# The gate's score table is projected from unnormalised rows and corrected afterwards; the indicators and one exponential move

### What does this kernel compute?

```python
def _layernorm(x, axis=-1, eps=1e-05):
    m = jnp.mean(x, axis=axis, keepdims=True)
    v = jnp.var(x, axis=axis, keepdims=True)
    return (x - m) / jnp.sqrt(v + eps)

def _L0_gnn_ref(x, W, bias, edge_row, edge_col, edge_val):
    h = x @ W
    msgs = h[edge_col] * edge_val[:, None]
    return jax.ops.segment_sum(msgs, edge_row, num_segments=3125) + bias

def _forward(x, ...):
    h = (x_flat @ W_gat).reshape(M, HEADS, NUM_EXPERTS)
    a_src = (h * att_src).sum(-1)
    a_dst = (h * att_dst).sum(-1)
    e = jax.nn.leaky_relu(a_src[src] + a_dst[dst], negative_slope=0.2)
    ...  # softmax over the edges of each dst, agg = sum of h[src] * alpha
    scores = _layernorm(agg, ln_gamma, ln_beta).reshape(M, HEADS, NUM_EXPERTS).mean(1)
    topk_s, topk_i = jax.lax.top_k(scores, TOP_K)
    w = jax.nn.softmax(topk_s, axis=-1)
    for ei in range(NUM_EXPERTS):
        g = jnp.where(topk_i == ei, w, 0.0).sum(-1)
        hh = jax.nn.gelu(x @ W1[ei] + b1[ei], approximate=False)
        out = out + g[..., None] * (hh @ W2[ei] + b2[ei])

x = x + _L0_gnn_ref(_layernorm(x), L0_gnn_W, L0_gnn_bias, src, dst, edge_weight)
x = x + _L0_ffn_ref(_layernorm(x)[None], ...)[0]
```

### What was edited?

The projection of the table no longer waits for the normalisation. It takes the rows as they are, and each table row is put together afterwards as (raw projection) x 1/deviation + (-mean/deviation) x (column sums of the weights); those sums are made once, early, by a product with ones. For this the rows are transposed twice: raw for the table (copies out of the banks by ScalarE), and then normalised for `xT` (copies by VectorE), after the projections. Both share `xT`'s space. The statistics are no longer split in two parts, the twenty and ten unread products become twelve, and they no longer wait for the sorted edges to be taken. The 25 indicators `before` and their product are placed while the projections run. The exponential of the fifth block of columns moves from the remainder tile to the last full expert block, ahead of the copies of the last expert's rows. The remainder tile computes 53 columns in place of 128 in its first layer.

```diff
+        raw_rows = GT[:, C2 - NT:C2, :]
+        wgat_sum = sb("wgat_sum", [P, ROW])
-        LN_PARTS = (range(0, 8), range(8, NT))
-        TAKE_LAG = 2
-        WARM = 20
+        ROOT_AT = 14
+        WARM = 12
+        JOIN_AT = EX
...
# SyncE
-            sp.wait_ge(S["proj_taken_b"], NT)
+            sp.wait_ge(S["table_ready"], 1)
             sp.dma_start(gat_dram.rearrange("(t p) r -> p t r", p=P), GT[:, 0:NT, :]).then_inc(S["table_sent"], 16)
...
# ScalarE, ln_b_act
+            def copy_raw(t):
+                act.wait_ge(S["raw_T"], t + 1)
+                nc.scalar.activation(xT[:, :, t * P:(t + 1) * P], turned_b(t).rearrange("p (k n) -> p k n", k=KD), ACT.Copy
+                                     ).then_inc(S["raw_copied"], 1)
+            def take(t):
+                act.wait_ge(S["proj_mm_b"], t + 1)
+                nc.scalar.activation(raw_rows[:, t, :], projected_b(t), ACT.Copy).then_inc(S["proj_taken_b"], 1)
...
-            for n, tiles in enumerate(LN_PARTS):
-                act.wait_ge(S["var_b"], n + 1)
-                nc.scalar.activation(rstd[:, 1, tiles[0]:tiles[-1] + 1], rstd[:, 0, tiles[0]:tiles[-1] + 1], ACT.Sqrt).then_inc(S["std_b"], 1)
-                act.wait_ge(S["scale_b"], n + 1)
-                for t in tiles:
-                    apply(t)
+            for t in range(NT + 2):
+                if t < NT:
+                    copy_raw(t)
+                if t > 1:
+                    take(t - 2)
+                if t == ROOT_AT:
+                    act.wait_ge(S["var_b"], 1)
+                    nc.scalar.activation(rstd[:, 1, :], rstd[:, 0, :], ACT.Sqrt).then_inc(S["std_b"], 1)
+            act.wait_ge(S["scale_b"], 1)
+            for t in range(NT):
+                apply(t)
...
# ScalarE, experts
-            def block_act(i, first):
+            def block_act(i, first, joined=None):
                 for e in range(EX + 1):
+                    if joined is not None and e == JOIN_AT:
+                        exponentials(NBLK - 1, joined)
                     if e < EX:
                         hidden(BLK, e, (i * EX + e) * KH, (i * EX + (e - 1)) * TB)
...
-            block_act(NBLK - 1, False)
+            block_act(NBLK - 1, False, ex_e[:, :, 0:ENDS[NBLK - 2] - ENDS[NBLK - 3]])
...
-                    hidden(P, e, (NBLK * EX + e) * KH, all_before - TB if e == 0 else all_before + e - 1)
+                    hidden(N_LAST, e, (NBLK * EX + e) * KH, all_before - TB if e == 0 else all_before + e - 1)
...
-                if e == 2:
-                    exponentials(NBLK - 1, ex_e[:, :, 0:ENDS[NBLK - 2] - ENDS[NBLK - 3]])
...
# TensorE, ln_b_pe
+            for n in range(WARM):
+                last = nc.tensor.matmul(bank[7][:, 0:512], ident_h[:, :], iota16[:, :], start=True, stop=True)
+            last.then_inc(S["warm_mm"], 1)
+            pe.wait_ge(S["warm_mm"], 1)
+            pe.wait_ge(S["agg_free"], K1 + AGG)
...
             def project(t):
-                pe.wait_ge(S["xT_done"], t + 1)
+                pe.wait_ge(S["raw_copied"], t + 1)
...
             for t in range(NT + 2):
-                if t == len(LN_PARTS[0]):
-                    pe.wait_ge(S["proj_taken_b"], 4)
-                    unread_products(2, WARM // 2)
                 if t < NT:
-                    transpose(t)
+                    if t >= 4:
+                        pe.wait_ge(S["raw_copied"], t - 3)
+                    if t == 2:
+                        pe.wait_ge(S["perm_taken"], 1)
+                    transpose(t, xs[:, t, :]).then_inc(S["raw_T"], 1)
                 if t > 1:
                     project(t - 2)
+            pe.wait_ge(S["raw_copied"], NT)
+            pe.wait_ge(S["before_ready"], NT)
+            pe.wait_ge(S["proj_taken_b"], NT - 1)
+            for t in range(NT):
+                last = nc.tensor.matmul(bank[7][:, 0:1], before[:, t, :], ones16[:, :], start=(t == 0), stop=(t == NT - 1))
+            last.then_inc(S["first_mm"], 1)
+            for t in range(NT):
+                pe.wait_ge(S["xn_ready_b"], t + 1)
+                if t >= 4:
+                    pe.wait_ge(S["xT_done"], t - 3)
+                transpose(t, xn[:, t % T5, :]).then_inc(S["xn_T_b"], 1)
...
# TensorE, after the counting turns
+            pe.wait_ge(S["wgat_ready"], 1)
+            for k in range(KD):
+                last = nc.tensor.matmul(bank[2][:, 0:ROW], ones[:, :], wgat_sb[:, k, :], start=(k == 0), stop=(k == KD - 1))
+            last.then_inc(S["wgat_sum_mm"], 1)
...
# VectorE, after perm_taken
+            for t in range(NT):
                 steps.mark(V.bn_stats(stats[:, t, :], xs[:, t, :]))
...
+            steps.wait()
+            for t in range(NT):
+                steps.mark(V.bn_aggr(mv[:, t, :], stats[:, t, :]))
+            steps.wait()
+            inverse_deviation(rstd, mv[:, :, 1], "b")
...
+            steps.mark(V.tensor_tensor(rows_of, of_tile(mv[:, :, 0]), wgat_sum[:, :].unsqueeze(1).to_broadcast([P, NT, ROW]), ALU.mult))
             for t in range(NT):
                 V.tensor_scalar(before[:, t, :], iota_k[:, 0:P], float(C2), bucket[:, 4, t:t + 1], ALU.mult, ALU.is_ge
                                 ).then_inc(S["before_ready"], 1)
+            dve.wait_ge(S["proj_taken_b"], NT)
+            steps.done(V.tensor_tensor(raw_rows, raw_rows, of_tile(rstd[:, 3, :]), ALU.mult))
+            V.tensor_tensor(rows_of, rows_of, raw_rows, ALU.add).then_inc(S["table_ready"], 1)
...
+            for t in range(NT):
+                dve.wait_ge(S["xn_T_b"], t + 1)
+                V.tensor_copy(xT[:, :, t * P:(t + 1) * P], turned_b(t).rearrange("p (k n) -> p k n", k=KD)).then_inc(S["xT_done"], 1)
```

More of the change, by code:

```diff
@@ L377, in gnn_moe_kernel @@
             sums_a squares_a scale_a var_a std_a xn_ready_a xn_T_a xnT_copied_a proj_mm_a proj_taken_a
-            var_b std_b scale_b xn_ready_b xn_T_b warm_mm proj_mm_b proj_taken_b xT_done
+            var_b std_b scale_b xn_ready_b xn_T_b warm_mm raw_T raw_copied wgat_ready wgat_sum_mm table_ready proj_mm_b proj_taken_b xT_done
             hots_ready hots_used group_copied group_T_mm group_T_copied ogc_ready moved_mm
@@ L894, in ln_b_pe, with transpose @@
         def ln_b_pe(pe):
[L896 to L899, removed]
+            for n in range(WARM):
[3 more added lines that the diff above has]
+            pe.wait_ge(S["agg_free"], K1 + AGG)
+            def transpose(t, rows):
                 for k in range(KD):
-                    last = nc.tensor.transpose(turned_b(t)[:, k * P:(k + 1) * P], xn[:, t % T5, k * P:(k + 1) * P], ident[:, :])
-                last.then_inc(S["xn_T_b"], 1)
+                    last = nc.tensor.transpose(turned_b(t)[:, k * P:(k + 1) * P], rows[:, k * P:(k + 1) * P], ident[:, :])
+                return last
             def project(t):
-                pe.wait_ge(S["xT_done"], t + 1)
+                pe.wait_ge(S["raw_copied"], t + 1)
                 if t >= 4:
@@ L1084, in _ @@
             last.then_inc(S["perm_mm"], 1)
-            pe.wait_ge(S["agg_free"], K1 + AGG)
-            pe.wait_ge(S["perm_taken"], 1)
             ln_b_pe(pe)
@@ L1107, in down @@
                     last.then_inc(S["down_mm"], 1)
[L1109 to L1112, removed]
             pe.wait_ge(S["first_copied"], 1)
-            nc.tensor.matmul(bank[5][0:P - 1, 0:1], ident[:, 1:P], first_f[:, 0:1], start=True, stop=True).then_inc(S["first_mm"], 1)
+            nc.tensor.matmul(bank[6][0:P - 1, 0:1], ident[:, 1:P], first_f[:, 0:1], start=True, stop=True).then_inc(S["first_mm"], 1)
             pe.wait_ge(S["first_copied"], 2)
@@ L1131, in _ @@
                 if e < EX:
-                    up(P, e, NBLK * BLK, (NBLK * EX + e) * KH)
+                    up(N_LAST, e, NBLK * BLK, (NBLK * EX + e) * KH)
                 if e:
@@ L1418, in _ @@
                                            wide.rearrange("p k (h e) -> p k h e", e=EX), AX, ALU.add))
+            dve.nop().then_inc(S["wgat_ready"], 1)
             dve.wait_ge(S["xn_T_a"], NT)
@@ L1443, in _ @@
             steps.wait()
+            dve.wait_ge(S["wgat_sum_mm"], 1)
+            steps.done(V.tensor_copy(wgat_sum[:, :], bank[2][:, 0:ROW]))
             dve.nop().then_inc(S["places_ready"], 1)
@@ L1515, in _ @@
             dve.nop().then_inc(S["perm_taken"], 1)
-            def gather_stats(t):
+            for t in range(NT):
                 steps.mark(V.bn_stats(stats[:, t, :], xs[:, t, :]))
[L1521 to L1555, removed]
+            steps.wait()
@@ new lines, in _, with of_tile @@
+            for t in range(NT):
+                steps.mark(V.bn_aggr(mv[:, t, :], stats[:, t, :]))
+            steps.wait()
+            inverse_deviation(rstd, mv[:, :, 1], "b")
+            steps.done(V.scalar_tensor_tensor(mv[:, :, 0], mv[:, :, 0], -1.0, rstd[:, 3, :], ALU.mult, ALU.mult))
+            dve.nop().then_inc(S["scale_b"], 1)
+            rows_of = GT[:, 0:NT, :]
+            def of_tile(v):
+                return v.unsqueeze(2).to_broadcast([P, NT, ROW])
```

(17 more changed lines are left out.)

### What did one profiled run look like?

One profiled execution on the slowest core, in us unless ns is written; L12 is line 12 of the kernel. 1 busy time (PEld: TensorE's weight loads), 2 busy tenths in 40 slices (PEclk: granted clock), 3 DMA queues, 4 the chain that ended last, 5 costly groups with the idle time before them and its releaser, 6 DMA issues.

```text
span 1329.2 us, 21665 instructions
## 1 busy us (share of the span) xinstructions
PE 1039.8 (78%) x4553; PEld 695.6 (52%) x4553; DVE 819.7 (62%) x2676; ACT 795.7 (60%) x1921; POOL 755.6 (57%) x811
## 2 busy tenths in 40 slices
PE   1385988757888988777666776889999999999336
PEld 0263655436676766443333433646566665767325
DVE  6999998587877778877878776820111303012657
ACT  4477999925776677499988885322333324334134
POOL 2150000265777777777777776067777777777440
PEclk9897888757778678789999898889999999999558
DMA  4020000223555555333333335312221122212942
GB/s 138 4 96 6 0 0 0 76 87 126 174 198 175 174 175 198 103 106 104 105 104 106 103 106 87 128 22 54 57 57 41 41 44 54 57 32 59 342 168 89
DMA packets 73335, 126.13 MB, mean 95 GB/s; under 512 B 20700, under 2 KB 51234, under 8 KB 73298
## 3 DMA queue, kind: packets, MB, share of 16 engines
q0 software_dynamic: 31728, 64.95, 18.5%
q1 hardware_dynamic: 38428, 57.60, 12.7%
q10 hardware_dynamic: 3142, 3.20, 0.7%
HBM read 102.19 MB, written 23.49 MB: 95 GB/s over the span
## 4 chain that ended last, share of the span: by engine, by line
PE 45%; DVE 18%; DMA 18%; issue 7%; ACT 6%; POOL 3%; ACTq 1%; DVEq 1%; SPq 0%; POOLq 0%
DMA big_m<-h_rows,region 17%; PE bank L1095 13%; PE bank L1104 13%; PE bank L1030 10%; PE bank L1059 2%; POOL big_m L556 2%; PE bank L971 2%; DVE big_w L1197 2%; PE bank L993 2%; ACT big_g L715 1%; DVE big_g L1441 1%; DVE xs L1392 1%; DVE big_g L1353 1%; DVE big_t L1353 1%; ACT big_m L688 1%
## 5 line engine op out<-in xcount | busy, mean ns | idle before, releaser
L556 POOL DMA_INDIRECT big_m<-h_rows,region x440 | 422.3, 960 | 297.8 <-issue 205.8
L1030 PE MATMUL bank<-big_m 128*128 128x256 f32 x880 | 323.8, 487 | 131.7 <-DMA big_m<-h_rows,region 90.0
L570 POOL DMA_INDIRECT big_g<-gat_rows,src_sorted x281 | 275.6, 981 | 130.2 <-issue 85.4
L1030 PEld LDWEIGHTS bank<-big_m 128*128 128x128 f32 x880 | 178.5, 234 | 252.9 <-issue 106.6
L1392 DVE TENSOR_TENSOR xs<-xs,bank 128x256 f32 x440 | 182.9, 416 | 121.6 <-PE bank L1030 95.4
L1104 PE MATMUL bank<-big_w,big_h 128*128 128x256 f32 x800 | 185.2, 379 | 1.8 <-ACT big_y L787 1.8
L1095 PE MATMUL bank<-big_t,big_w 128*128 (+1 forms) x448 | 178.5, 554 | 0.6 <-DVEq L1573 0.6
L1104 PEld LDWEIGHTS bank<-big_w,big_h 128*128 128x128 f32 x800 | 145.3, 190 | 35.9 <-issue 8.6
L1614 DVE TENSOR_TENSOR big_g<-big_g,region 128x752 f32<-128x752 f32 (+2 forms) x6 | 5.6, 940 | 202.8 <-ACT region L793 202.8
L1095 PEld LDWEIGHTS bank<-big_t,big_w 128*128 128x128 f32 x448 | 80.0, 193 | 88.3 <-issue 84.2
L778 ACT ACTIVATE big_h<-bank,b_sb 128x512 f32<-128x512 f32 (+1 forms) x112 | 71.0, 642 | 89.8 <-PE bank L1095 88.9
(11 more groups left out here) (366 smaller groups left out, 1540.9 us busy)
## 6 DMA issues: line engine op xcount, KB each, us to landing
big_t<-gat_key_rows SPq DMA_DIRECT2D x24, 768.0 KB, 4.7
expert_rows<-big_y SPq DMA_DIRECT2D x24, 512.0 KB, 2.9
big_m<-h_rows,region POOLq DMA_INDIRECT x440
big_g<-gat_rows,src_sorted POOLq DMA_INDIRECT x281, 2.4
big_w<-in_L_ffn_W SPq DMA_DIRECT2D x8, 512.0 KB, 7.4
big_g<-expert_rows SPq DMA_DIRECT2D x7, 512.0 KB, 13.4
h_rows<-big_y SPq DMA_DIRECT2D x25, 128.0 KB, 1.7
xs<-in_x ACTq DMA_DIRECT2D x1, 3072.0 KB
```

The source lines that it names most:

```text
L556: pool.indirect_dma_start(rows[:, k % slots, :], None, table, bass.IndirectOffsetOnAxis(ap=numbers[:, k:k + 1], axis=0)).then_inc(landed[k ...
L570: pool.indirect_dma_start(GT[:, k, :], None, gat_dram, bass.IndirectOffsetOnAxis(ap=src_sorted[:, k:k + 1], axis=0)).then_inc(gat_in[sum(k ...
L1030: nc.tensor.matmul(agg_bank(u), S1[:, u, :], msgs[:, u, :], start=True, stop=True).then_inc(S["slots_free"], 1)
```

### How fast was the old version?

| | us |
|---|---|
| three runs: median (lowest to highest) | 1335.53 (1331.80 to 1341.39) |
| the profiled execution: time, span | 1331.11, 1329.2 |
| busy in the span: TensorE, VectorE, ScalarE, GpSimd | 1039.8, 819.7, 795.7, 755.6 |
| 832 to 846: TensorE, VectorE, ScalarE busy, granted clock | 11.33, 11.88, 4.27, 0.89 |
| 846 to 863: the same | 16.09, 14.60, 8.78, 0.89 |
| 863 to 871: the same | 1.82, 6.93, 0.00, 0.53 |
| 890 to 1215: the same | 325.00, 49.64, 110.09, 1.00 |
| one copy of 128x256 from a bank on ScalarE (line 787) | 0.385 |
| a tile's transposes and projection, one after the other (lines 901 and 909): at full clock, from 852; at the lower one, from 844 | 0.62; 1.17 |

### Did it help?

Run time went down by 0.74%.

The changed kernel takes 1325.59 us (median of nine runs, 1323.73 to 1327.97), the kernel before 1335.53 us (1331.80 to 1345.43). The ratio is 0.9926, 95% interval 0.9908 to 0.9945: 9.9 us less. The forecast was 1328 us, 1319 to 1337. The two profiled executions differ by less, 5.9 us (spans 1329.2 and 1323.3).

The account below looks back on a forecast made before the run. Gathers and experts run side by side and meet near 1231; the sum followed the gathers to the last block: 6.3 + 3.2 = 9.5 us earlier, about 2 us back, 7.5 us less, so 1328 us, 1319 to 1337.

Parts of the forecast that it names:

- Table: Ahead of the row gathers: raw transposes starting near 836 put the first gather near 862.5 us, 6.3 us earlier.
- Experts: Start of the expert stage, after 25 tiles are normalised, transposed and copied: near 868.7 us, only 2.2 us earlier.
- Exponential: Last gather block: with the exponential moved up it starts as soon as its gathers land, 3.2 us gained.
- Two microseconds back: Last store of the sums against expert-row loads, plus half a microsecond early for column sums: about 2 us lost.
- The other side, a falling clock: Table load opens a TensorE gap; tiles left take 1.17 us, not 0.62; about 1340 us; slower by over 1%: 0.06.

### Why was the prediction right in its time and wrong in two terms?

**The main cause.** The table of scores, projected from raw rows, is ready without waiting for any statistics. Both chains that run side by side behind it start earlier by this: the first row gather comes 25.0 us after the statistics begin instead of 34.6 (9.5 us earlier), and the experts' first product 31.8 us after instead of 36.7. With the new table kept and the exponential put back to its old place the ratio is 0.9942 (0.9927 to 0.9957), beside 0.9926 (0.9908 to 0.9945) for the full change, while the kernel before with only the exponential moved gains nothing (1.0012, 0.9998 to 1.0026). With the 25 indicators made late it is 0.9940, with one unread product instead of twelve 0.9934. No run put the old projection back alone, so the table is held to be the cause because nothing else that was undone took the gain away. The remainder tile's 53 columns were not tried either. In the traces they are worth little: with the exponential in its old place ScalarE took 16.4 us with them, and 16.6 before, from the last full block's last copy of expert rows to the last copy of all.

**Which chain pays.** In its sum the forecast let the gathers alone set the end. The runs show that both must come early. With the exponential put back the last wait is for the experts, and the gathers' 9.5 us earns nothing by itself: the last block stands 10.2 us after its last gather ended. With the exponential moved the last wait is for the gathers.

**Table, 6.3 us forecast, 9.5 measured: right mechanism, a term too small, mostly by its adding up.** The forecast took the transposes to start near 836, then 15 us of copies and 1.5 us for a table load and the root, and wrote "about 854" for the last score. These numbers give 852.5. It then added two combinations, 0.8 us each in the trace, and 6 us, and wrote 862.5; from 852.5 these give 860.1. So 2.4 of the missing 3.2 us stood in no term. The table load of 1.28 us ahead of the root did not happen: the root took 0.21 us between two copies. The trace of the kernel before had shown this already, where neither root has a load in front of it:

```profile
837.89 0.21 ACT L642 ACTIVATE rstd<-rstd 128x8 f32<-128x8 f32 x1 [17.41 <-DVEq L1184]
```

Against that the copies kept a pace of 0.62 us a tile, the pace of TensorE, and not ScalarE's 0.585. The last score came 17.9 us after the start of the statistics, where the forecast had 19.8, and the first gather 7.1 us after the last score, where it had 8.5.

**Experts, 2.2 us earlier forecast; 5.0 measured at their start and 8.0 a little later.** The first 32 products took 14.0 us instead of 17.0, since the granted clock read 1.00 from 865 to 880, where before it read 0.80 from 870 to 888, behind a wait of 5.26 us for the indicators. The last expert row was copied 8.3 us earlier, counted from the first statistics (before, then changed):

```profile
1232.34 0.38 ACT L787 ACTIVATE big_y<-bank 128x256 f32<-128x256 f32 x1 [2.32 <-PE bank L1106]
...
1223.36 0.38 ACT L804 ACTIVATE big_y<-bank 128x256 f32<-128x256 f32 x1 [2.32 <-PE bank L1133]
```

In the changed kernel the time does not show it, because the gathers end the stage. It had to be there: with the 25 indicators made after the table instead of in the wait, the experts started 5.5 us later, and the last block's exponential came 2.9 us late behind the last expert row.

**Exponential, 3.2 us forecast: the step that failed.** The sum took the time from the last gather's end to the last block's start, 4.7 us before, and cut it to about 1.5. That happened (1.4). What the sum put at nothing is what VectorE's 20 scans of the fifth block meet once they are no longer held back: before, they ran as the gathers were ending; now they run with 11 gathers to go, and one gather takes 5.0 us instead of 0.95. In the kernel before, moving only the exponential brought the same 5.0 us gather, and the time did not fall. Making the fifth block's scans wait for the last gathers removed it.

In the changed kernel the size of the term stays open. With the exponential put back the stream of 281 gathers takes 358.2 us and the last block waits 10.2 us; with it moved the stream takes 368.2 us and the last block waits 1.4. The sums, 368.4 and 369.6 us, are nearly the same, but 4.1 us of the longer stream lie in the third and fourth blocks, which the move does not touch. What the move itself does in these two traces is save 8.8 us of waiting and cost 5.2 us of held gathers. That makes 3.6 us, an estimate from these rows; the times give 2.1 us, with an interval from about -1 to 5. If the 3.2 us came true in the full change, it was by luck: more was saved than forecast, because the gathers came early by more than the experts, and a cost that the forecast did not have took the rest.

On the cause of the hold, the Trainium skill says in "SBUF — State Buffer", section "Who interferes with whom", that a VectorE instruction with two SBUF inputs contends with a GpSimd instruction that reads SBUF, and that the ports which the two engines share are an exclusive lock. The scans read two tensors in SBUF, and the gathers have their row numbers there. The trace agrees in so far as a 0.94 us gather became 5.02 us under the scans, and in no kernel whose scans lay elsewhere. That the ports are the reason was only argued: one hold lasted while some 13 separate scans followed each other, and no run tried the ports apart from the scans.

**Two microseconds back, forecast; 1.6 measured.** From the last block's start to the end of the span 93.6 us became 95.2. The last store of the sums took 8.0 us from issue to the first gather that waits for it (1236.2 to 1244.2), 6.5 before (1243.7 to 1250.2). With the exponential put back it took 5.4. That the loads of expert rows are what it meets was only argued.

**The sum.** In the two traces: 0.7 us from the front, 9.5 from the table, 3.3 from the last block's wait, less 6.0 for the longer stream of gathers and 1.6 at the tail, is 5.9 us, the difference of the spans. The runs say 9.9 (interval 7.3 to 12.3, from the ratio). How much the scan blocks hold the gathers differs between traces (all holds together 5.4 to 15.5 us in the seven traces, the most in the changed kernel's), so one pair of traces does not carry the size of the gain. The forecast of 7.5 us lies between the two, helped by luck: in the traces the table gave 3.2 us more than forecast, the longer stream took 6.0 that the forecast did not have, and front and tail gave 1.1 back.

**The other side, a falling clock: did not occur, but is near.** The forecast named a gap at the root, a lower clock and tiles of 1.17 us instead of 0.62 as the way to a loss (its 14 us on top of 1328 make 1342, not 1340). With twelve unread products ahead the clock read 1.00 through all tiles. With one, TensorE stood 1.15 us in mid-pipeline, the clock fell about 3 us later, and the last tiles took 1.17 us. Since the clock was up at the start with one product too, the twelve served here to start the tiles so late that the root never made them wait; that is a reading of the two traces, and no run tried the late start without the products.

### What carries over to other kernels?

When the row a product needs is scaled and shifted per row, project the raw row and correct the small result: the statistics leave the path. When work is released earlier by moving what held it back, look at what runs at the new time and shares something with it; a wait removed from one engine's queue came back here as a longer stream on another. Where two chains end together, price a gain on each from the one that ends last after the change, not before it: here the gathers' gain needed the experts' gain beside it. Look in the trace of the kernel before whether an operation has a table load in front of it, before a load is priced, and add up the terms once more.

### What did the runs show of the hardware that was not expected?

- VectorE's 20 scans of 128x75 (6.36 us in all) held one indirect gather of GpSimd for 5.02 us (5.03 in one) in all four kernels where they fell into the middle of the stream of gathers; it ended 0.8 us after the last scan. From the start of that gather the separate scans acted as one block. Under the 47-column scans (4.97 us) the longest gather took 3.3 to 3.6 us in some places and 2.4 us or less in others, in kernels that do not differ there; what decides it was not found.
- The granted clock fell to its lower level (0.62 mean over 845 to 852) soon after a gap of 1.15 us in a dense sequence, and not during the 10 us of small products before the gap, at one tile in 0.62 us. The kernel before shows the same: a gap of 1.39 us that ended at 840.1, and slow products from 843.0. The changed kernel had a gap of 0.55 us at 835 and kept its full clock.
- ScalarE's root needed no table load between copies in the changed kernel (0.21 us at 844.25), and neither did the two roots of the kernel before (0.21 and 0.22 us); changing between exponential and Gelu cost 1.28 us each time.
